# The expert selection of the first mixture: one-step selects, expert numbers read four at a time, the hidden biases by a one-hot product

## The chip, the cores and the metric

The kernel runs on one core of a Trainium2 chip. The core has five engines with an instruction stream each: TensorE (PE in the rows, matrix products; PEld is its weight load), VectorE (DVE), ScalarE (ACT), GpSimd (POOL) and SyncE (SP), which here only issues transfers. They meet through semaphores. An engine's queue also carries instructions that work on registers; the rows write them with a q, as DVEq. The metric is the device time of one execution in microseconds (us): 288.06 us is the median of three runs of the kernel before, 287.61 and 288.07 us the lowest and the highest.

## The reference, cut to what matters

The input is 8 images of 64 channels by 24 by 24 pixels. Two blocks follow each other. Each has a token mixer (in the first a 1x1 convolution, products of channel pairs and two more 1x1 convolutions; in the second a 3x3 convolution) and a mixture of experts. The change is in the mixture of the first block:

```python
logits = jnp.mean(x, axis=1) @ Wr + br                 # one row per IMAGE, 8 experts
routing_weights = softmax(logits)
scale = where(expected_loads > capacity, capacity / expected_loads, 1.0)
routing_weights = softmax(routing_weights * scale)
top_w, top_i = top_k(routing_weights, 2)               # 2 experts per image
top_w = softmax(top_w)
h = gelu(xf @ W1[e] + b1[e])                           # 64 -> 128
y = h @ W2[e] + b2[e]                                  # 128 -> 64
out = _layer_norm(sum over the 2 experts of top_w * y + x, gamma, beta)
```

Every pixel of an image goes to the same two experts, so the kernel finds 16 expert numbers (8 images times 2) and computes only those 16 experts' products.

## The kernel before

Channels lie on partitions. Images 0 to 3 are on partitions 0 to 63 (half 0) and images 4 to 7 on 64 to 127 (half 1), so that a pair p stands for the images p and 4 + p, and a tile of 128 partitions and 2304 columns is the whole batch. Nothing is scheduled at run time: the table `ORDER` lists, for each of PE, ACT and DVE, the steps in the order in which they are issued, and each step waits on semaphores for its operands. GpSimd and SyncE have their own short programs. The table `MIX0` says which weights stand where in one tile, `mix0`.

Around the change the run goes as follows. When the block's second normalization is done (`N` holds the normalized tokens), `router` on DVE works through a chain of small operations on 8 partitions, most of which wait for the one before (`then`). Between them PE multiplies small things (`route_logits`, `route_loads`, `route_picks`) and ACT takes exponentials. Semaphore `rt` counts DVE's steps; `RT_IDX` is the count at which the 16 expert numbers stand as integers in `picki`, on one partition. From there:

- `pick_w1` on DVE (L1229 to L1233) copies the chosen W1 (64 by 128) of half 0, and GpSimd (L992 to L996) that of half 1, into `w1sel`. Each copy needs its expert number in a register of its own engine: a load from `picki`, a pair of bound checks, an address computation, then the copy.
- `select` on ACT (L905 to L915) copies the chosen W2 with b1 as a 65th column into `w2b1sel`, and `select_scaled` (L917 to L926) multiplies it by the weight of the expert into `w2sel`; GpSimd does both for pairs 2 and 3 (L998 to L1011).
- The two weights per image come from a Tanh on ACT. DVE spreads them over experts and images (L1207 to L1212), PE sums them over 8 partitions (`weights`, L661 to L667), DVE copies the result to `pickb` and `wdT`, PE makes the mixed b2 from `wdT` (`bias`), and DVE copies it to `b2sel`.
- `hidden0 n` on PE (L689 to L705) is the product with W1 of pair p = n // 4 and expert k = n // 2 % 2, both halves; ACT then takes Gelu with b1 as bias (L934). `down0 p k` on PE (L707 to L718) is the product with W2, and DVE adds b2 and the input (L1239).

While PE waits in this stretch it runs matmuls whose results nobody reads: `warm n` (L529) and `unread n` (L519).

Of the kernel before, what the change touches and what calls it, by code (L numbers as in the profile page):

```python
# [11 lines left out]
EXP = 8  # L12
# [47 lines left out]
    "wr": EXP, "br": EXP, "iota": EXP, "eye8": 8, "diag": 16, "half": BATCH,  # L60
    "ones8": 128, "b2": CH, "gamma": 1, "beta": 1, "w1": EXP * F0, "w2b1": EXP * (CH + 1),
# [56 lines left out]
RT_SUM, RT_L1, RT_SOFT1, RT_PICKED, RT_L2, RT_IDX, RT_DIFF, RT_WD, RT_WB, RT_WDT, RT_B2 = 1, 3, 5, 11, 12, 13, 15, 21, 22, 23, 24  # L118
# [55 lines left out]
def second_mixture():  # L174
# [3 lines left out]
    for n in range(0, STEPS, 2):  # L178
# [12 lines left out]
        root 1 1, root 1 2, warm 2, spread 1 3, spread 1 4, unread 3, spread 1 5, warm 2, route_logits, warm 2, route_loads, warm 2, route_picks, warm 4,  # L191
        hidden0 0, weights, unread 5, hidden0 2, bias, down0 0 0, hidden0 4, down0 0 1, hidden0 6, down0 1 0, hidden0 8, down0 1 1, hidden0 10, root 2 0, down0 2 0, hidden0 12, down0 2 1, spread 2 0, spread 2 1, hidden0 14, spread 2 2,
# [10 lines left out]
        router, select 0, hidden0 0, select_scaled 0, hidden0 1, hidden0 2, hidden0 3, select 1, hidden0 4, hidden0 5, select_scaled 1, hidden0 6, hidden0 7,  # L203
# [36 lines left out]
def build(nc, x, early_in, mix0_in, late_in, gates_hbm, out):  # L240
# [4 lines left out]
    with ctx:  # L245
# [60 lines left out]
        picki = sb("picki", [1, BATCH * 2], I32)  # L306
        best8 = sb("best8", [8, EXP])
# [4 lines left out]
        w2b1sel = sb("w2b1sel", [128, 4 * PAIRS, CH + 1])  # L312
# [52 lines left out]
        sel_w1, sel_w1p, sel_w2, sel_b1 = sem("sel_w1"), sem("sel_w1p"), sem("sel_w2"), sem("sel_b1")  # L365
        sel_w2p, sel_b1p = sem("sel_w2p"), sem("sel_b1p")
# [35 lines left out]
        def shift_group(queue, landed, c, t, parts):  # L402
# [70 lines left out]
        def _(pe):  # L473
# [186 lines left out]

            def weights():  # L661

                pe.wait_ge(rt, RT_WD)
                pe.matmul(PS[:, 5, 32:48], M("ones8", 8), pickd[:, 1, :, :].rearrange("p b c -> p (b c)"),
                          start=True, stop=True)
                pe.matmul(PS[0:8, 5, 0:8], r8[:, 14, :], M("eye8", 8), start=True, stop=True,
                          skip_group_check=True).then_inc(rt_pe, 1)  # L667

            def bias():
# [3 lines left out]
                for half in range(2):  # L673
                    mm = pe.matmul(PS[64 * half:64 * half + 64, 5, 16:16 + PAIRS], M("b2", 8), wdT[:, PAIRS * half:PAIRS * half + PAIRS],
                                   start=True, stop=True, skip_group_check=True)
                mm.then_inc(rt_pe, 1)

            def hidden0(n):
# [4 lines left out]
                pe.wait_ge(sel_w1, 2 * p + k + 1)  # L683
                pe.wait_ge(sel_w1p, 2 * p + k + 1)
# [17 lines left out]
            def down0(p, k):  # L702

                pe.wait_ge(f0_act, 4 * p + 2 * k + 2)
                pe.wait_ge((sel_w2, sel_w2p)[p // 2], 2 * (2 * (p % 2) + 1) + k + 1)  # L705
# [83 lines left out]
            def down(q, g, b):  # L789
# [15 lines left out]
                for r in range(TEAM):  # L805
# [8 lines left out]
                    "route_picks": route_picks, "weights": weights, "bias": bias, "unread": unread, "warm": warm, "hidden0": hidden0,  # L814
# [8 lines left out]
        def _(act):  # L823
# [81 lines left out]
            def select(p):  # L905

                act.wait_ge(rt, RT_IDX)
                act.wait_ge(w2_less, 4)
                w2b1 = M("w2b1").rearrange("p (e n) -> p e n", e=EXP)
                for half in range(2):  # L910
                    b = PAIRS * half + p
# [545 lines left out]
```

## Time and profile before

| | kernel before |
|---|---|
| median of three runs | 288.06 us (287.61 to 288.07) |
| profiled execution | its span is 284.1 us, from the first to the last instruction; 3.96 us of the median lie around it |
| DVE busy | 157.7 us (56%), 363 instructions |
| ACT busy | 144.0 us (51%), 231 instructions |
| POOL busy | 34.0 us (12%), 75 instructions |
| granted TensorE clock | 1.000 of full speed over the span (full speed is the upper of its two levels, 2.4 GHz; the lower is 1.2 GHz) |

Of the profiled execution the span alone is recorded. Busy time doesn't count register instructions, waits or the issue of transfers. The stage of the change lies between 79 and 95 us. The profile's chain of waits starts at the last instruction and follows back, at each step, what released it; a stretch of that chain is a stretch in which any delay moves the end.

### The profile page before, as it was taken

The page shows a single profiled execution, that of the slowest core. Times are in us where ns is not written, and L with a number is a line of the kernel's source. Part 1 is how long each engine was busy: PE and PEld are TensorE (multiplying, and loading weights), DVE is VectorE, ACT ScalarE, POOL GpSimd, SP SyncE. Part 2 cuts the span into 40 slices and gives each one's busy share as a digit, 9 for nine tenths or more (in the row PEclk, how much of TensorE's full clock was granted, in tenths as well). Part 3 has the DMA queues.
Part 4 walks back from the last instruction along what each step waited for, and adds up shares of the span by engine and source line. Part 5 has one row for each costly group of instructions (what it writes and reads, how often), then busy time and mean ns, then how long its engine had stood idle before and what let it go on. Part 6 is the DMA issues. An engine that isn't in the chain of part 4 may idle for free.

```text
span 284.1 us, 6438 instructions
## 1 busy us (share of the span) xinstructions
PE 269.6 (95%) x2456; PEld 138.9 (49%) x2456; DVE 157.7 (56%) x363; ACT 144.0 (51%) x231; POOL 34.0 (12%) x75
## 2 busy tenths in 40 slices
PE   8899899999899898999989999999999999999993
PEld 6464333345664456657356434533444444444672
DVE  5576987886753375546735148473344444443444
ACT  3643343535368565056612445265555656666671
POOL 6224546300026100000000000000000000000000
PEclk9999999999999999999999999999999999999999
DMA  7726868670000000000029980000876900800010
GB/s 192 287 50 179 224 201 231 198 268 0 0 2 1 2 1 2 2 0 2 0 41 203 208 156 0 2 0 14 178 157 134 201 0 3 163 24 0 2 40 21
DMA packets 11566, 24.09 MB, mean 85 GB/s; under 512 B 2192, under 2 KB 4400, under 8 KB 11408
## 3 DMA queue, kind: packets, MB, share of 16 engines
q1 hardware_dynamic: 9808, 19.19, 27.5%
q0 software_dynamic: 1328, 3.84, 5.4%
q10 hardware_dynamic: 400, 0.66, 0.8%
q8 instruction: 20, 0.33, 0.5%
q14 instruction: 10, 0.08, 0.1%
HBM read 14.73 MB, written 1.33 MB: 57 GB/s over the span
## 4 chain that ended last, share of the span: by engine, by line
PE 82%; DVE 9%; issue 3%; ACT 3%; DVEq 1%; ACTq 0%
PE PS L785 22%; PE PS L808 22%; PE PS L740 6%; PE PS L615 5%; PE PS L511 5%; PE PS L567 3%; PE PS L545 3%; PE PS L713 2%; PE PS L695 2%; PE PS L519 2%; PE PS L604 2%; DVE h L1141 2%; PE PS L754 2%; PE PS L580 1%; DVE roots L1052 1%
## 5 line engine op out<-in xcount | busy, mean ns | idle before, releaser
L785 PE MATMUL PS<-N,late 64*64 64x512 f32 (+1 forms) x640 | 70.6, 550 | 0.0
L951 ACT ACTIVATE amp<-PS,late 128x1024 f32<-128x1024 f32 (+1 forms) x40 | 39.1, 1025 | 34.4 <-PE PS L785 34.4
L951 ACT ACTIVATE h<-PS,late 128x1024 f32<-128x1024 f32 (+1 forms) x40 | 39.1, 1025 | 29.4 <-PE PS L785 29.4
L785 PEld LDWEIGHTS PS<-N,late 64*64 64x64 f32 x640 | 26.1, 132 | 33.1 <-issue 32.1
L808 PE MATMUL PS<-amp,late 64*64 64x512 f32 (+1 forms) x320 | 35.3, 548 | 0.0
L808 PE MATMUL PS<-h,late 64*64 64x512 f32 (+1 forms) x320 | 35.0, 548 | 0.0
L1316 DVE SCALAR_TENSOR_TENSOR D<-PS,late,moved 128x512 f32<-128x512 f32 (+1 forms) x24 | 14.8, 657 | 28.5 <-PE PS L808 22.9
L1316 DVE SCALAR_TENSOR_TENSOR D<-PS,late,gB_odd 128x512 f32<-128x512 f32 x16 | 11.3, 747 | 28.9 <-PE PS L808 28.9
L1322 DVE TENSOR_TENSOR X<-D,X 128x512 f32<-128x512 f32 (+1 forms) x40 | 25.3, 633 | 2.1
L411 POOL DMA_DIRECT2D moved<-amp x40 | 19.7, 497 | 22.3 <-DMA moved<-amp 12.9
L849 ACT ACTIVATE Q<-PS 128x384 f32<-128x384 f32 x24 | 11.6, 489 | 20.9 <-PE PS L511 20.8
L808 PEld LDWEIGHTS PS<-h,late 64*64 64x64 f32 x320 | 13.8, 133 | 16.3 <-issue 15.6
L1141 DVE TENSOR_TENSOR h<-moved,amp 128x384 f32<-128x384 f32 x40 | 19.8, 546 | 3.2 <-PE PS L615 2.9
L808 PEld LDWEIGHTS PS<-amp,late 64*64 64x64 f32 x320 | 13.5, 133 | 15.7 <-issue 14.3
L615 PE MATMUL PS<-h,early 128*64 128x384 f32 x96 | 19.8, 507 | 1.2 <-DVE h L1141 1.0
L511 PE MATMUL PS<-X,early 128*128 128x384 f32 x48 | 19.7, 533 | 0.3 <-DVE N L1080 0.3
L740 PE MATMUL PS<-img,late 64*64 64x288 f32 x288 | 18.4, 404 | 0.6 <-issue 0.6
L567 PE MATMUL PS<-rows,stat_sel 96*128 96x128 f32 x90 | 14.3, 288 | 2.2 <-DVE yraw L1300 0.9
L567 PEld LDWEIGHTS PS<-rows,stat_sel 96*128 96x128 f32 x90 | 11.7, 190 | 8.1 <-issue 5.6
L740 PEld LDWEIGHTS PS<-img,late 64*64 64x64 f32 x288 | 11.8, 132 | 6.8 <-issue 2.0
L934 ACT ACTIVATE amp<-PS,w2b1sel 128x576 f32<-128x576 f32 x16 | 11.0, 734 | 5.0 <-PE PS L695 4.8
L874 ACT ACTIVATE amp<-PS,bnw 128x384 f32<-128x384 f32 x12 | 7.4, 665 | 11.9 <-PE PS L580 11.9
(154 smaller groups left out, 295.0 us busy)
## 6 DMA issues: line engine op xcount, KB each, us to landing
gB_odd<-gates_hbm SPq DMA_DIRECT2D x4, 1024.0 KB, 13.8
moved<-amp SPq DMA_DIRECT2D x40, 96.0 KB, 3.3
moved<-amp POOLq DMA_DIRECT2D x35, 96.0 KB, 3.0
moved<-gates_hbm SPq DMA_DIRECT2D x4, 512.0 KB, 7.4
moved<-gates_hbm SPq DMA_DIRECT2D x2, 1024.0 KB, 9.8
late<-late_in SPq DMA_DIRECT2D x1, 1852.0 KB, 7.6
moved<-gates_hbm SPq DMA_DIRECT2D x4, 256.0 KB, 5.6
mix<-mix_in SPq DMA_DIRECT2D x1, 897.0 KB, 8.9
```

The source lines that it names most:

```text
L411: queue.dma_start(moved[MID * s:MID * s + rows, n % SLOTS, :, :], amp[64 * (s // 2) + d:64 * (s // 2) + d + rows, c, :, :]).then_inc(lande ...
L511: pe.matmul(psum(ln_bank(i, c)), E("center"), X[:, chunk(c)], start=True, stop=True).then_inc(LN[i]["centered"], 1)
L567: mm = pe.matmul(PS[:, ln_bank(i, c), k * STAT:(k + 1) * STAT], stat_sel[:, cs.index(c), k], rows[:, ROWS_AT[i] + b, :], start=True, stop= ...
L615: mm = pe.matmul(PS[64 * half:64 * half + 64, Y_BANK[c % 2], 0:BANK], w, gram[:, 2 * (t % 2) + half, :], start=t == 0, stop=t == GT - 1, s ...
L740: mm = pe.matmul(PS[o:o + 64, 2 * CONV_PAIR[p] + j, 0:HALFPIX], w[q, tap, :], iv[q, j * ROWS + dy:j * ROWS + dy + ROWS, dx:dx + WD], start ...
L785: mm = pe.matmul(PS[64 * r:64 * r + 64, 2 * ring(n) + half, 0:w], L("w1")[rows, u:u + 64], N[rows, a:a + w], start=True, stop=True, skip_g ...
L808: mm = pe.matmul(PS[64 * half:64 * half + 64, down_bank(m) + r, 0:w], L("w2")[rows, u:u + CH], hid(n, half)[rows, 0:w], start=b == 0, stop ...
L849: act.activation(cols(Q, c), psum(ln_bank(i, c)), ACT.Square).then_inc(LN[i]["squared"], 1)
L951: act.activation(h2[n // 2 % 2][:, 2 * (n % 2):2 * (n % 2) + 2, 0:w], pair(ring(n), w), ACT.Gelu, bias=L("b1")[:, BLOCKS * g + b:BLOCKS * ...
L1141: ve.tensor_tensor(gram[:, 2 * (t % 2) + half, :], src, amp[:, c, half, :], ALU.mult).then_inc(gram_done, 1)
L1316: ve.scalar_tensor_tensor(out=tmp[r][:, 0:w], in0=PS[:, down_bank(m) + r, 0:w], scalar=L("b2")[:, e:e + 1], in1=gB[q % 2][:, e, 0:w], op0= ...
L1322: ve.tensor_tensor(X[:, a:a + w], tmp[r][:, 0:w], X[:, a:a + w], ALU.add).then_inc(o_add, 1)
```

## The change

The edits, in the order of the diff:

1. GpSimd copies all 16 chosen W1, in 16 copies of 64 partitions, in the order in which `hidden0` uses them; DVE and ACT copy none.
2. W2 is selected and multiplied by its weight in one DVE instruction (`pick_w2`, 16 of them). ACT's `select` and `select_scaled` and GpSimd's share go.
3. Each of DVE and GpSimd reads the expert numbers by four loads of four (`chosen`), and all 16 before its first select. `picki` is written in the order of use.
4. b1 becomes a table of its own, 8 by 128. DVE makes a one-hot of the expert numbers (`hot`, 8 by 16), and PE multiplies it with b1 (`first_bias`) into 16 columns, which DVE copies to `b1sel`. All Gelus of this mixture wait for that (`RT_B1`).
5. The one-hot also gives `wdT` (a product and a sum on DVE), where before two compares, a sum and a matmul gave it.
6. On PE `warm 4` ahead of `hidden0 0` becomes `warm 2, first_bias, warm 1`, and `unread 5` goes. `down0 0 0` waits for `b2sel` only ahead of its second half of columns.

```diff
@@ ORDER, PE
-        ... route_picks, warm 4,
-        hidden0 0, weights, unread 5, hidden0 2, bias, down0 0 0, ...
+        ... route_picks, warm 2, first_bias, warm 1,
+        hidden0 0, weights, hidden0 2, bias, down0 0 0, ...
@@ ORDER, ACT
-        router, select 0, hidden0 0, select_scaled 0, hidden0 1, hidden0 2, hidden0 3, select 1, hidden0 4, hidden0 5, select_scaled 1, hidden0 6, hidden0 7,
+        router, hidden0 0, hidden0 1, hidden0 2, hidden0 3, hidden0 4, hidden0 5, hidden0 6, hidden0 7,
@@ new, read by DVE and by GpSimd
+        def chosen(engine):
+            out = []
+            for n in range(0, 2 * BATCH, 4):
+                out += nc.values_load_multi_w_load_instructions(picki[0:1, n:n + 4], engines=(engine,), min_val=0, max_val=EXP - 1)[1]
+            return out
@@ PE
+            def first_bias():
+                pe.wait_ge(rt, RT_HOT)
+                pe.matmul(PS[:, 5, B1_AT:B1_AT + 2 * BATCH], M("b1", 8), hot[:, 0, :], start=True, stop=True, skip_group_check=True).then_inc(rt_pe, 1)
...
-                pe.wait_ge(sel_w1, 2 * p + k + 1)
-                pe.wait_ge(sel_w1p, 2 * p + k + 1)
+                pe.wait_ge(sel_w1, 2 * (2 * p + k) + 2)
...
-                        pe.wait_ge(rt, RT_B2)
+                        pe.wait_ge(rt, RT_HOT)
...
                 for j in range(2):
+                    if (p, k, j) == (0, 0, 1):
+                        pe.wait_ge(rt, RT_B2)
@@ ACT, hidden0
-                act.wait_ge((sel_b1, sel_b1p)[p // 2], 2 * (2 * (p % 2) + half) + k + 1)
+                act.wait_ge(rt, RT_B1)
@@ GpSimd
-                for k in range(2):
-                    e = pool.value_load(picki[0:1, 2 * b + k:2 * b + k + 1], min_val=0, max_val=EXP - 1)
-                    pool.tensor_copy(w1sel[64:128, p, k, :], w1[64:128, bass.ds(e, 1), :]).then_inc(sel_w1p, 1)
...
+            experts = chosen(mybir.EngineType.Pool)
             for p in range(PAIRS):
                 for k in range(2):
+                    for half in range(2):
+                        rows = slice(64 * half, 64 * half + 64)
+                        e = experts[2 * (2 * p + k) + half]
+                        pool.tensor_copy(w1sel[rows, p, k, :], w1[rows, bass.ds(e, 1), :]).then_inc(sel_w1, 1)
@@ DVE, router
+                then(ve.tensor_scalar(hot[:, 0, :], PS[0:8, 4, 16:32], M("mine", 8), None, ALU.is_equal))
+                assert step[rt.name] == RT_HOT
...
-                then(ve.tensor_copy(expert, expert8[:, 0:2]))
-                pick_w1(0, 0)
+                ve.wait_ge(rt_pe, 4)
+                then(ve.tensor_copy(b1sel[:, :], PS[:, 5, B1_AT:B1_AT + 2 * BATCH]))
+                assert step[rt.name] == RT_B1
+                experts = chosen(mybir.EngineType.DVE)
                 ve.wait_ge(rt_act, 3)
                 for k in range(2):
                     then(ve.tensor_scalar(pickv[:, 2 + k:3 + k], r8[:, 12, 1:2], (-0.5, 0.5)[k], 0.5, ALU.mult, ALU.add))
-                then(ve.tensor_scalar(r8[:, 15, :], M("iota", 8), expert[:, 0:1], weight[:, 0:1], ALU.is_equal, ALU.mult))
-                then(ve.tensor_scalar(r8[:, 14, :], M("iota", 8), expert[:, 1:2], weight[:, 1:2], ALU.is_equal, ALU.mult))
-                ve.tensor_tensor(pickd[:, 1, :, :], diag, weight.unsqueeze(1).to_broadcast(wide), ALU.mult)
-                then(ve.tensor_tensor(r8[:, 14, :], r8[:, 14, :], r8[:, 15, :], ALU.add))
+                then(ve.tensor_tensor(pickd[:, 1, :, :], diag, weight.unsqueeze(1).to_broadcast(wide), ALU.mult))
...
+                then(ve.tensor_tensor(hot[:, 1, :], hot[:, 0, :], pickb[0:8, :], ALU.mult))
+                then(ve.tensor_reduce(wdT[:, :], hot[:, 1, :].rearrange("p (b k) -> p b k", k=2), AX, ALU.add))
...
+            def pick_w2(experts, p):
...
+                        ve.tensor_scalar(w2sel[:, b, k, :], w2[:, bass.ds(e, 1), :], pickb[:, 2 * b + k:2 * b + k + 1], None, ALU.mult).then_inc(sel_w2, 1)
```

What now stands where, engine by engine. GpSimd's stream before, from the point at which `picki` is ready; a TENSOR_LOAD reads expert numbers into registers, an ISA is a register instruction (the rows of the trace below split them into FUSED_REGOPS and SEQ_ASSERT):

```order
L995 TENSOR_LOAD picki [waits rt,mix0_ld,img0]
L995 ISA x2
L996 ISA
L996 COPY w1sel<-mix 64x128
L995 TENSOR_LOAD picki
L995 ISA x2
L996 ISA
L996 COPY w1sel<-mix 64x128
```

The same place on GpSimd after the change:

```order
L418 TENSOR_LOAD picki [waits rt,mix0_ld,img0]
L418 ISA x8
L418 TENSOR_LOAD picki
L418 ISA x8
L418 TENSOR_LOAD picki
L418 ISA x8
L418 TENSOR_LOAD picki
L418 ISA x8
L988 ISA
L988 COPY w1sel<-mix 64x128
L988 ISA
```

Before, the first copy stood behind one load and three register instructions; now it stands behind four loads and 33 of them. Two instructions per number, the first being the compare of the bounds and the second the assertion, are as many as before.

DVE's stream before, at the step of `router` that follows the scaled difference of the two exponentials:

```order
L1204 CAST r<-expert 8x2 [waits rt]
L1232 TENSOR_LOAD picki [waits mix0_ld,rt]
L1232 ISA x2
L1233 ISA
L1233 COPY w1sel<-mix 64x128
L1208 TENSOR_SCALAR pickv<-r 8x1 [waits rt_act]
L1208 TENSOR_SCALAR pickv<-r 8x1 [waits rt]
```

The same place on DVE after the change:

```order
L1184 COPY b1sel<-PS 128x16 [waits rt_pe,rt]
L418 TENSOR_LOAD picki [waits rt]
L418 ISA x8
L418 TENSOR_LOAD picki
L418 ISA x8
L418 TENSOR_LOAD picki
L418 ISA x8
L418 TENSOR_LOAD picki
L418 ISA x8
L1189 TENSOR_SCALAR pickv<-r 8x1 [waits rt_act]
L1189 TENSOR_SCALAR pickv<-r 8x1 [waits rt]
```

All of DVE's register reads now stand between the copy of the biases and the first instruction of the weights (`pickv`).

PE's stream after the change, from the product that gives the expert numbers to the first `down0`:

```order
L666 MATMUL PS<-pickd,mix 128x16 [waits rt]
L537 MATMUL PS<-early,fill 128x256 [waits amp_done,first_ld,filled]
L537 MATMUL PS<-early,fill 128x256
L672 MATMUL PS<-hot,mix 128x16 [waits rt]
L537 MATMUL PS<-early,fill 128x256 [waits amp_done,first_ld,filled]
L705 MATMUL PS<-N,w1sel 128x288 [waits ln1_normed,sel_w1]
L705 MATMUL PS<-N,w1sel 128x288 x3
L677 MATMUL PS<-pickd,mix 128x16 [waits rt]
L705 MATMUL PS<-N,w1sel 128x288 [waits f0_act,ln1_normed,sel_w1]
L705 MATMUL PS<-N,w1sel 128x288 x3
L685 MATMUL PS<-wdT,mix 64x4 [waits w2_less,rt]
L685 MATMUL PS<-wdT,mix 64x4
```

Before, two more of the L537 kind (L529 there) stood ahead of the first product with W1, and five unread ones of 128 columns between the weights and the second.

## Rows read from the trace of the kernel before

**Rows 1.** The page's first part: busy us, share of the span, instructions.

```profile
PE 269.6 (95%) x2456; PEld 138.9 (49%) x2456; DVE 157.7 (56%) x363; ACT 144.0 (51%) x231; POOL 34.0 (12%) x75
```

**Rows 2.** Chain of waits, 70 to 135 us: start us, us, engine, tile, line.

```profile
79.65 0.17 DVE picki L1198
...
80.53 0.56 DVEq L1232
81.12 0.21 DVEq L1232
...
81.54 0.23 DVE w1sel L1233
...
81.81 1.24 PE PS L695 x8
...
83.50 1.31 PE PS L519 x10
...
86.24 0.17 DVE b2sel L1223
...
86.55 1.19 PE PS L713 x8
...
94.66 0.83 DVE D L1239
```

**Rows 3.** Stretches of the run: us, busy us (x) per engine, granted clock, DMA.

```profile
86.50:94.70 8.20, 8.15 (x58) 4.25 (x60) 1.79 (x6) 6.50 (x16) 5.56 (x16) 1.00 0.00 1
...
283.80:283.90 0.10, 0.00 (x0) 0.00 (x0) 0.00 (x0) 0.00 (x0) 0.00 (x0) 0.91 0.00 0
```

**Rows 4.** Lines L995 and L996, GpSimd: ns min/median/max, first and last start.

```profile
L995 POOLq TENSOR_LOAD <-picki x8: 281/287/507, 79.9 to 85.0; - x8
L995 POOLq FUSED_REGOPS  x8: 152/152/187, 80.5 to 85.3; - x8
L995 POOLq SEQ_ASSERT  x8: 18/18/32, 80.7 to 85.5; - x8
...
L996 POOLq FUSED_REGOPS  x8: 55/55/60, 80.8 to 85.5; - x8
L996 POOL COPY w1sel<-mix x8: 290/292/317, 80.9 to 85.7; 64x128 f32 x8
```

**Rows 5.** GpSimd in order of time: start us, us, line, op [idle before].

```profile
81.60 0.32 POOL L996 COPY w1sel<-mix 64x128 f32 x1 [0.41 <-issue]
...
85.67 0.29 POOL L996 COPY w1sel<-mix 64x128 f32 x1 [0.39 <-issue]
```

**Rows 6.** Lines L1232 and L1233, DVE's queue, the same columns.

```profile
L1232 DVEq TENSOR_LOAD <-picki x8: 298/302/555, 80.5 to 89.1; - x8
L1232 DVEq FUSED_REGOPS  x8: 190/190/206, 81.1 to 89.5; - x8
L1232 DVEq SEQ_ASSERT  x8: 23/23/35, 81.4 to 89.7; - x8
...
L1233 DVEq FUSED_REGOPS  x8: 69/69/69, 81.4 to 89.7; - x8
```

**Rows 7.** DVE in order of time, 79 to 84 us.

```profile
79.13 0.22 DVE L1195 TENSOR_SCALAR r<-best 8x8 f32<-8x8 f32 x1
...
80.03 0.27 DVE L1202 TENSOR_SCALAR r<-r 8x1 f32<-8x1 f32 x1
...
82.66 0.16 DVE L1211 TENSOR_TENSOR pickd<-mix,pickv 8x16 f32<-8x16 f32 x1
...
83.93 0.16 DVE L1216 COPY pickb<-PS 128x16 f32<-128x16 f32 x1
```

**Rows 8.** PE in order of time, 77 to 80 us and its end.

```profile
77.69 1.13 PE L529 MATMUL PS<-early,fill 128*128 128x256 f32 x4
79.15 0.39 PE L658 MATMUL PS<-pickd,mix 8*128 8x16 f32 x2 [0.33 <-DVE pickd L1193]
...
278.60 1.07 PE L808 MATMUL PS<-amp,late 64*64 64x256 f32 x16
```

More of the change, by code:

```diff
@@ L306, in build @@
         picki = sb("picki", [1, BATCH * 2], I32)
+        hot = sb("hot", [8, 2, BATCH * 2])
+        b1sel = sb("b1sel", [128, BATCH * 2])
         best8 = sb("best8", [8, EXP])
@@ L673, in bias @@
                 for half in range(2):
-                    mm = pe.matmul(PS[64 * half:64 * half + 64, 5, 16:16 + PAIRS], M("b2", 8), wdT[:, PAIRS * half:PAIRS * half + PAIRS],
+                    mm = pe.matmul(PS[64 * half:64 * half + 64, 5, B2_AT:B2_AT + PAIRS], M("b2", 8), wdT[:, PAIRS * half:PAIRS * half + PAIRS],
                                    start=True, stop=True, skip_group_check=True)
@@ L813, in _ @@
                     "products": products, "spread_l1": spread_l1, "fc": fc, "route_logits": route_logits, "route_loads": route_loads,
-                    "route_picks": route_picks, "weights": weights, "bias": bias, "unread": unread, "warm": warm, "hidden0": hidden0,
+                    "route_picks": route_picks, "first_bias": first_bias, "weights": weights, "bias": bias, "unread": unread, "warm": warm, "hidden0": hidden0,
                     "down0": down0, "conv": conv, "logits": logits, "turn_all": turn_all, "hidden": hidden,
@@ L903, in router @@
                 act.activation(r8[:, 12, 1:2], r8[:, 12, 0:1], ACT.Tanh, scale=0.5).then_inc(rt_act, 1)
[L905 to L911, printed above, removed]
-                    for k in range(2):
-                        n = 2 * (2 * p + half) + k
-                        e = act.value_load(picki[0:1, 2 * b + k:2 * b + k + 1], min_val=0, max_val=EXP - 1)
-                        act.activation(w2b1sel[:, n, :], w2b1[:, bass.ds(e, 1), :], ACT.Copy).then_inc(sel_b1, 1)
-            def select_scaled(p):
-                for half in range(2):
-                    b = PAIRS * half + p
-                    for k in range(2):
-                        n = 2 * (2 * p + half) + k
-                        act.wait_ge(sel_b1, n + 1)
-                        act.wait_ge(rt, RT_WB)
-                        wk = pickb[:, 2 * b + k:2 * b + k + 1]
-                        act.activation(w2sel[:, b, k, :], w2b1sel[:, n, 0:CH], ACT.Copy, scale=wk).then_inc(sel_w2, 1)
             def hidden0(n):
@@ L955, in _ @@
                     "amplify": amplify, "l1": l1,
-                    "products": products, "fc": fc, "router": router, "select": select, "select_scaled": select_scaled, "hidden0": hidden0, "gate": gate,
+                    "products": products, "fc": fc, "router": router, "hidden0": hidden0, "gate": gate,
                     "hidden": hidden}
@@ L1190, in router @@
                 wide = [8, BATCH, 2]
-                expert = r8[:, 13, 0:2]
                 weight = pickv[:, 2:4]
@@ L1213, in router @@
                 assert step[rt.name] == RT_WD
-                pick_w1(0, 1)
-                ve.wait_ge(rt_pe, 4)
-                then(ve.tensor_copy(pickb[:, :], PS[:, 5, 32:48]))
+                ve.wait_ge(rt_pe, 5)
+                then(ve.tensor_copy(pickb[:, :], PS[:, 5, WEIGHT_AT:WEIGHT_AT + 2 * BATCH]))
                 assert step[rt.name] == RT_WB
-                then(ve.tensor_copy(wdT[:, :], PS[0:8, 5, 0:8]))
+                then(ve.tensor_tensor(hot[:, 1, :], hot[:, 0, :], pickb[0:8, :], ALU.mult))
@@ L1219, in router @@
+                then(ve.tensor_reduce(wdT[:, :], hot[:, 1, :].rearrange("p (b k) -> p b k", k=2), AX, ALU.add))
                 assert step[rt.name] == RT_WDT
-                pick_w1(1, 0)
-                pick_w1(1, 1)
-                ve.wait_ge(rt_pe, 5)
-                then(ve.tensor_copy(b2sel[:, :], PS[:, 5, 16:16 + PAIRS]))
+                pick_w2(experts, 0)
+                ve.wait_ge(rt_pe, 6)
+                then(ve.tensor_copy(b2sel[:, :], PS[:, 5, B2_AT:B2_AT + PAIRS]))
                 assert step[rt.name] == RT_B2
-                for b in range(2, PAIRS):
-                    for k in range(2):
-                        pick_w1(b, k)
```

72 lines of the change are left out of this document (29 added, 43 removed).

## The prediction, made before the changed kernel ran

> **What bounds the kernel now.** I read the page's busy times first, then the chain of waits, then single lines of the stage, and last the stretches. PE is busy for 95% of the span [rows 1], so the end moves with PE wherever PE doesn't wait. In the stage of the change the chain leaves PE: it runs over DVE's expert numbers at 79.65, the register reads at 80.53 and 81.12, the first W1 copy at 81.54, the first product with W1 at 81.81, filling matmuls at 83.50, `b2sel` at 86.24 and the first `down0` at 86.55 [rows 2]. From there to 94.7 PE is busy 8.15 of 8.20 us [rows 3], and the next thing on the chain is DVE's sum at 94.66, which waits for PE [rows 2]. So two dates count: when PE may start `hidden0 0`, and when it is through `down0 0 0` (87.74, from 86.55 and 1.19). What ACT and GpSimd do behind the second date hides under PE; freeing them there earns nothing.
>
> **What a register read costs.** Before, one number on GpSimd takes a load of 287 ns (the first 507), a compare of 152, an assertion of 18, an address of 55 [rows 4]. Copies follow each other every 0.68 us (81.60 to 85.67, six steps) [rows 5]. The four durations are 0.51 us of it; 0.17 us is the handing over, about 0.03 between register instructions and 0.08 at the copy. On DVE the four are 302 (first 555), 190, 23 and 69 ns [rows 6]; the load ends at 81.09 and the compare starts at 81.12 [rows 2], again 0.03.
>
> The change saves 12 of 16 loads per engine, but not one compare or assertion, and all of them now stand ahead of the first select. Is the compare's time its own, or a wait for the loaded value, which the other three of a load would not have? The compare is 1.25 times as long on DVE as on GpSimd (190 to 152), the address instruction too (69 to 55), while the load is only 1.05 times (302 to 287) [rows 4, 6]. It scales as register work does, so I take it in full, 16 times. The load of four is not in the trace. From below it costs one load of one; from above four of them.
>
> **GpSimd.** Its load starts at 79.94 as now (79.9 in [rows 4]). Sum: loads 0.507 + 3 x 0.287 = 1.37; 16 x (0.152 + 0.018) = 2.72; 36 handings of 0.03 = 1.08. That ends at 85.11. Address and handing over add 0.17: first copy at 85.28. From then the engine sets the pace, 0.292 us a copy plus some 0.03, so the second starts at 85.60 and ends at 85.89, and `hidden0 0` starts at 85.93 instead of 81.81, 4.1 us late. Two copies every 0.64 us are faster than PE's 1.24 us a step [rows 2], so later W1 are never waited for.
>
> **DVE.** The expert numbers are there at 79.82 as now. `hot` (0.22, as the operation at 79.13 with one scalar from a tile [rows 7]) starts at 79.84, the reciprocal at 80.09, the difference at 80.28, and its 0.27 [rows 7] ends at 80.55. PE is in `warm 2` from 79.5 (79.15 and 0.39) for the 1.13 us of the row at 77.69; then `first_bias` at 80.6; its result is copied 0.50 us later, as 79.15 to 79.65 shows for the product of the same size [rows 2, 8]. Copy at 81.10, register reads from 81.30. The tanh has come by then. Loads 0.555 + 3 x 0.302 = 1.46; 16 x (0.190 + 0.023) = 3.41; 36 handings of 0.034 = 1.22: 6.09 us, to 87.39. Two steps for `pickv` (0.17 each), `pickd` at 87.80 (0.16 [rows 7]), PE's `weights` at 87.99, `pickb` copied at 88.50 (0.16 [rows 7]), product and sum of `wdT` 0.19 each with the copy's 0.16: `wdT` is there at 89.05.
>
> **PE.** `hidden0 0` runs 85.93 to 87.17, `weights` 87.99 to 88.38, `hidden0 2` to 89.6, `bias` to 89.8. The first half of `down0 0 0` starts at 89.85, when two W2 are selected. For the operation that selects and scales, the nearest rows are 0.22 us (one scalar, 8 columns) and 0.27 us (two scalars) [rows 7]; I take 0.25, four from 89.2 to 90.2. Behind them DVE copies `b2sel` (90.25 to 90.41), the second half of `down0 0 0` starts at 90.46 and ends at 91.05. Against 87.74 that is 3.3 us late. The 12 further selects, 3 us of DVE, lie under the 8 us of PE. The cut of fillers (1.31 us at 83.50 [rows 2]) removes work from a time in which PE would wait anyway, the larger first weight transfer is long landed, and one-hot, `first_bias` and `b1sel` are in the sum. Nothing behind gives the 3.3 us back, since PE leads from there on. The profiled span would be 284.1 + 3.3 = 287.4 us; with the 3.96 us between span and median, **291.4 us**. If selecting costs 0.2 or 0.3 us instead of 0.25, the sum moves by 0.2 us either way; with the handing over, 290.6 to 292.3 us is this case's own range.
>
> **Rivals.**
>
> *The clock falls in the new gap.* PE would be empty from 81.5 (80.6, 0.39 for `first_bias`, half of 1.13 for `warm 1`) to 85.93, 4.4 us. In the trace PE's last matmul ends at 279.67 (278.60 and 1.07) [rows 8], and the granted clock leaves 1.00 for its lower level, 1.2 GHz, at about 283.85 [rows 3]: 4.2 us empty before it fell. The nearest case, and it says that the gap could just reach it. No row shows how long the level would stay. If `hidden0 0` through `down0 0 0` run at half rate, their 1.24, 0.39, 1.24, 0.3 and 1.19 us double; `hidden0 0` ends at 88.4, `weights` at 89.2, `hidden0 2` at 91.7, `down0 0 0` at some 94.2: 6.4 us late, 294.5 us; if the clock is back after half of that, about 293. Against it: the small matmuls until 81.5 and a gap that only just reaches the length. The Trainium skill, "TensorE: Matmul & The Clock Gate", Part 1 (The HAM clock gate), says that an idle TensorE is throttled to half rate and that activity, not the programmer, releases it. By that rule the gap is the danger; the trace agrees with its 4.2 us at the end of the run.
>
> *Checks are cheap.* If only the first compare of a load takes long, and even that no longer than an address (55 and 69 ns), GpSimd wins 16 x 0.097 = 1.55 us and DVE 16 x 0.121 = 1.94. `hidden0 0` starts at 84.4, DVE is through at 85.45, `down0 0 0` ends at 89.1: 1.4 us late, 289.4 us. The scaling of 1.25 speaks against it.
>
> *Four numbers cost four loads.* 12 x 0.287 and 12 x 0.302 us more: at most 3.6 us on top, 295.0 us; halfway 293.2. That a load's time hardly changes from engine to engine (302 to 287) hints at a fixed trip, which speaks against it.
>
> *The other side: the reads vanish, faster.* Place: DVE's reads between `b1sel` and `pickv`. The way from DVE's last read to the end of `down0 0 0` is 91.05 - 87.39 = 3.66 us, so parity with 87.74 needs it at 84.1, 2.8 us after 81.30. Loads and their handings take 1.6 of these, which leaves 0.075 us a number; less than an assertion and two handings (0.09). Only if compare and assertion cost next to nothing does it tip; at nothing DVE is through at 82.9 and `down0 0 0` at 86.55, 1.2 us early: 286.9 us. No row points there.
>
> **How the numbers follow.** 291.4 us as summed, 0.50. Clock falls (293 to 294.5), 0.20. Checks cheap, 0.12. Loads of four dear, 0.08. Reads vanish or something unseen makes it faster, 0.07; in between, no change, 0.03. The range reaches from the cheap checks to the fallen clock, 289.1 to 294.7 us, and leaves out the faster case and the dearest loads. About 0.2% is what a measurement of this kernel can tell from no change: over 0.2% faster 0.07, within 0.03, over 0.2% slower 0.90.
>
> **What the changed profile would show.** Four loads per engine at `chosen`, each with four compares and assertions of 152 and 190 ns, 5.2 us on GpSimd from 79.9 and 6.1 us on DVE from 81.3; the first W1 copy near 85.3; PE idle some 4.4 us ahead of `hidden0 0` and released by GpSimd; idle again, 0.8 us, ahead of `weights`, released by DVE; `down0 0 0` through at 91; no gap of PE in the 7 us behind it; the granted clock 1.00 throughout. Wrong would be a first copy before 84, a compare of some 60 ns, a load of four near 1 us, a clock below 1.00 between 84 and 94, or a time of PE behind `down0 0 0` shorter than before.

## The result, and the profile of the changed kernel

The changed kernel took 294.31 us (median of 4 runs, 292.05 to 295.5) beside 288.03 us for the kernel before (4 runs, 287.61 to 288.07): a ratio of 1.0216, 95% interval 1.0169 to 1.0263, so slower, by 6.3 us where 3.3 were forecast. In the comparisons below three executions count for no ratio, because they were over 1.5% slower than the fastest of their kernel: 291.33 and 290.43 us of the kernel before, and 686.62 us of e9_before_nochecks. The direction and the range held; the case called likeliest did not occur alone. The delay that was summed and the fall of the clock, which the prediction had as a rival at 0.20, came together.

The profile's page of the changed kernel; below the busy times ([rows 1] are those of the kernel before) the granted TensorE clock in 40 slices of the span:

```profile
span 290.2 us, 6345 instructions
...
PE 270.4 (93%) x2444; PEld 138.0 (48%) x2444; DVE 158.6 (55%) x370; ACT 140.6 (48%) x215; POOL 30.7 (11%) x67
...
PEclk9999999999995999999999999999999999999998
```

PE has 12 matmuls fewer than before and yet 0.8 us more busy time. The 5 in the thirteenth slice (87.1 to 94.3 us) says why: there the clock stood at about half. PE in order of time (start us, us, line, operation, shapes, count, idle before and its releaser):

```profile
79.24 0.39 PE L666 MATMUL PS<-pickd,mix 8*128 8x16 f32 x2 [0.33 <-DVE pickd L1169]
...
80.94 0.70 PE L537 MATMUL PS<-early,fill 128*128 128x256 f32 x2
86.20 2.01 PE L705 MATMUL PS<-N,w1sel 64*128 64x288 f32 x8 [4.56 <-POOL w1sel L988]
88.14 0.60 PE L677 MATMUL PS<-pickd,mix 8*128 8x16 f32 x2
89.26 2.29 PE L705 MATMUL PS<-N,w1sel 64*128 64x288 f32 x8 [0.52 <-ACT amp L924]
91.48 0.38 PE L685 MATMUL PS<-wdT,mix 8*64 8x4 f32 x4
91.78 1.95 PE L725 MATMUL PS<-amp,w2sel 128*64 128x288 f32 x8
93.66 1.24 PE L705 MATMUL PS<-N,w1sel 64*128 64x288 f32 x8
```

The same time by stretches (stretch, its us, busy us of PE, PEld, DVE, ACT and POOL, granted clock, DMA share, GB/s):

```profile
84.00:86.00 2.00, 0.00 (x0) 0.00 (x0) 0.00 (x0) 0.00 (x0) 0.43 (x2) 1.00 0.00 0
...
86.50:88.00 1.50, 1.50 (x8) 0.69 (x4) 0.37 (x3) 0.00 (x0) 1.21 (x5) 0.51 0.00 0
88.00:92.00 4.00, 3.48 (x18) 2.27 (x18) 1.47 (x9) 1.82 (x3) 2.59 (x9) 0.50 0.01 2
...
93.50:95.00 1.50, 1.50 (x12) 0.86 (x12) 0.77 (x5) 0.07 (x1) 0.00 (x0) 1.00 0.00 0
```

How to read it: the product that gives the expert numbers stands at 79.24. PE is empty for 4.56 us, and GpSimd's copy (L988) ends that. `hidden0 0` starts at 86.20 and takes 2.01 us where it took 1.24 [rows 2]; `hidden0 2` takes 2.29, `down0 0 0` 1.95 for 1.19. The clock is 1.00 until about 86.5, at its lower level (1.2 GHz) from there to about 93.4, and back at 2.4 GHz behind that. To separate delay and clock, one measure is used that what happens elsewhere in the run doesn't touch: **the way**, from the start of the product that gives the expert numbers to the start of the matmuls behind `down0 0 0`. (The rows have that start 0.07 us ahead of the end of `down0 0 0`, as durations of neighbours overlap by so much.) In the kernel before that start is this row:

```profile
87.67 1.24 PE L695 MATMUL PS<-N,w1sel 64*128 64x288 f32 x8
```

So before the way was 8.52 us (79.15 [rows 8] to 87.67); after it is 14.42 (79.24 to 93.66). That is 5.90 us of the 6.3.

The reads themselves, by kind (ns min/median/max, first and last start us), to be set beside [rows 4, 6]:

```profile
L418 POOLq TENSOR_LOAD <-picki x4: 324/326/529, 80.0 to 84.1; - x4
L418 POOLq FUSED_REGOPS  x16: 147/147/182, 80.6 to 85.1; - x16
L418 POOLq SEQ_ASSERT  x16: 18/18/32, 80.8 to 85.3; - x16
L418 DVEq TENSOR_LOAD <-picki x4: 339/346/601, 81.3 to 86.1; - x4
L418 DVEq FUSED_REGOPS  x16: 183/183/206, 82.0 to 87.3; - x16
...
L1212 DVE TENSOR_SCALAR w2sel<-mix,pickb x16: 242/248/286, 89.8 to 94.0; 128x64 f32 x16
```

A load of four numbers takes 326 ns where one took 287, on DVE 346 where one took 302. The compare keeps its time, 16 times on each engine. That ended two rivals at once (cheap checks, dear loads of four). What stayed open was how the 5.9 us divide between reads and clock, which part of the reads is to blame, and whether the rest of the change is worth anything without them.

### The profile page after: what moved, and what is told of

Read it like the earlier page. It is cut to its first block, busy times and chain, and to the rows that moved or that the text cites. A ratio compares the mean times of both kernels' runs of the same rounds, so it can differ in the third digit from the quotient of the medians.

```text
span 290.2 us, 6345 instructions
## 1 busy us (share of the span) xinstructions
PE 270.4 (93%) x2444; PEld 138.0 (48%) x2444; DVE 158.6 (55%) x370; ACT 140.6 (48%) x215; POOL 30.7 (11%) x67
## 3 DMA queue, kind: packets, MB, share of 16 engines
HBM read 14.79 MB, written 1.33 MB: 56 GB/s over the span
## 4 chain that ended last, share of the span: by engine, by line
PE 79%; DVE 8%; issue 4%; ACT 4%; DMA 2%; POOLq 2%; DVEq 0%; ACTq 0%; POOL 0%
PE PS L797 22%; PE PS L820 22%; PE PS L752 6%; PE PS L623 5%; PE PS L519 4%; PE PS L575 3%; PE PS L705 3%; PE PS L553 3%; PE PS L725 3%; DMA X<-x_in 2%; PE PS L612 2%; PE PS L766 1%; DVE h L1118 1%; PE PS L588 1%; POOLq L418 1%
## 5 line engine op out<-in xcount | busy, mean ns | idle before, releaser
L519 PE MATMUL PS<-X,early 128*128 128x384 f32 x48 | 19.0, 511 | 1.3 <-DMA X<-x_in 0.8
L924 ACT ACTIVATE amp<-PS,b1sel 128x576 f32<-128x576 f32 x16 | 11.0, 735 | 16.6 <-PE PS L705 16.6
L705 PE MATMUL PS<-N,w1sel 64*128 64x288 f32 x64 | 11.7, 493 | 5.1 <-POOL w1sel L988 4.6
```

The source lines that it names most:

```text
L519: pe.matmul(psum(ln_bank(i, c)), E("center"), X[:, chunk(c)], start=True, stop=True).then_inc(LN[i]["centered"], 1)
L705: mm = pe.matmul(PS[:, 2 * hidden0_pair(n + half) + j, 0:HALFPIX], w1sel[q, p, k, :], N[q, a:a + HALFPIX], start=True, stop=True)
```

## The experiments

Of each the short edit, what was expected of it, and the result follow. "The way" is as above.

### The clock taken out of it: e1_fill

```diff
@@ ORDER, PE (of the changed kernel)
-        route_picks, warm 2, first_bias, warm 1,
+        route_picks, warm 2, first_bias, warm 9,
```

> The changed kernel with nine filling steps instead of one between first_bias and hidden0 0 (18 matmuls instead of 2, about 5.1 us at 0.57 us a step), so that PE is never empty there. Theory A: the reads of 16 numbers cost 3.3 to 3.6 us by themselves and the rest of the loss is the fallen clock. Then the granted clock stays 1.00 from 84 to 94 us, hidden0 0 starts at 86.2 as in the changed kernel, down0 0 0 ends at 91.2 to 91.4 instead of 93.73, and the time is 291.2 to 291.8 us. Rival B: the clock had nothing to do with it (PE waits for its inputs anyway): within 0.5 us of the changed kernel's profiled span.

PE of this kernel in order of time, the same columns:

```profile
82.81 4.15 PE L537 MATMUL PS<-early,fill 128*128 128x256 f32 x18
88.06 1.24 PE L705 MATMUL PS<-N,w1sel 64*128 64x288 f32 x8 [1.10 <-POOL w1sel L988]
90.00 0.39 PE L677 MATMUL PS<-pickd,mix 8*128 8x16 f32 x2 [0.69 <-DVE pickd L1190]
90.33 1.24 PE L705 MATMUL PS<-N,w1sel 64*128 64x288 f32 x8
...
92.16 1.19 PE L725 MATMUL PS<-amp,w2sel 128*64 128x288 f32 x8 [0.38 <-issue]
93.28 1.24 PE L705 MATMUL PS<-N,w1sel 64*128 64x288 f32 x8
```

It took 291.82 us (4 runs), beside 288.11 for the kernel before: 1.0142 (1.0070 to 1.0214). `hidden0 0` still comes 6.95 us behind the product (88.06 less 81.11), since GpSimd is no earlier, but it takes 1.24 us again and the way is 12.17 us (81.11 to 93.28). So of the 5.90 us the reads, with all else that the change moved, cost 12.17 - 8.52 = 3.65 and the clock 14.42 - 12.17 = 2.25. The clock's part can be summed from the rows above: 0.77 + 0.21 + 1.05 + 0.10 + 0.76 = 2.89 us of longer matmuls, less the 0.69 and 0.38 of idle time that they ate, plus 0.52 of a new one (the wait for ACT's Gelu), 2.34, which is as near to 2.25 as overlapping durations allow. The medians agree: 294.31 less 291.82 is 2.49 us.

### Fewer reads ahead of the first select: e2_fours and e8_fours_interleaved

The first reads the four numbers of a pair right ahead of the selects of that pair (DVE's first four right behind `pickd`), with all checks, on both engines:

```diff
@@ GpSimd
-            experts = chosen(mybir.EngineType.Pool)
             for p in range(PAIRS):
+                experts = chosen_four(mybir.EngineType.Pool, p)
@@ DVE, router
-                experts = chosen(mybir.EngineType.DVE)
...
+                first = chosen_four(mybir.EngineType.DVE, 0)
...
                 for p in range(1, PAIRS):
-                    pick_w2(experts, p)
+                    pick_w2(chosen_four(mybir.EngineType.DVE, p), p)
```

> The changed kernel, but each engine reads four numbers, uses them in its four selects, and reads the next four; DVE's first read stands behind the step that releases PE's weights. Same number of loads, compares and assertions. Theory A (what costs is that all 16 reads stand ahead of the first select): GpSimd's first copy at 81.7, hidden0 0 at 82.3, down0 0 0 through at 86.5 (87.74 in the kernel before), clock 1.00, 286.7 us. Rival C (other parts of the change cost the time: one GpSimd doing all W1, the one-hot and its matmul, fewer fillers): down0 0 0 still later than 89, time over 289.

It took 292.43 us (4 runs), 1.0187 (1.0108 to 1.0266): a miss by far. The way was short, 7.93 us (81.23 to 89.16), as hoped; the time went elsewhere. PE of this kernel in order of time:

```profile
96.10 2.19 PE L722 MATMUL PS<-amp,w2sel 128*64 128x288 f32 x8 [3.40 <-DVE D L1215]
```

DVE of the same kernel in order of time:

```profile
89.98 1.05 DVE L1209 TENSOR_SCALAR w2sel<-mix,pickb 128x64 f32 x4 [1.66 <-issue]
...
94.48 0.74 DVE L1209 TENSOR_SCALAR w2sel<-mix,pickb 128x64 f32 x4 [1.32 <-issue]
95.14 0.81 DVE L1215 SCALAR_TENSOR_TENSOR D<-PS,b2sel,N 128x576 f32<-128x576 f32 x1
```

The stretch behind PE's gap, the granted clock third from the end:

```profile
96.00:98.00 2.00, 1.90 (x8) 0.85 (x8) 0.00 (x0) 0.00 (x0) 0.00 (x0) 0.50 0.00 0
```

DVE works through its list in order. Its sum `D` of the first pair frees the bank that `down0 1 0` writes, and it stood behind three more reads (the "issue" idle of 1.3 to 1.7 us each) and the 12 selects. PE waited 3.40 us for it, and the clock fell within that gap, 3.0 us into it. The profiled execution had lost some 2 us before the stage as well, in a stretch at the lower clock that began at about 65 us, where no edit reaches: its product of the expert numbers starts at 81.23 for 79.15. The second kernel lays the sums of pair 0 and 1 between them, with nothing else changed:

```diff
@@ ORDER, DVE (of e2_fours)
-        router, down0 0 1, down0 1 1,
+        router, read 1, select 1, down0 0 1, read 2, select 2, read 3, down0 1 1, select 3,
```

> Reads in fours next to their use, with all bound checks, as in e2_fours, but DVE's first sum (D of pair 0, for which down0 1 0 waits) stands between the selects of pair 1 and the read for pair 2, and the second ahead of the selects of pair 3. Theory A: e2_fours lost behind down0 0 0 only because its first sum stood behind twelve selects and three reads; here down0 0 0 is through at d 8.0 and PE has no gap over 0.5 us until 95 us, no clock fall there, 0.6 us under the kernel before, 287.4 us. Rival: the reads on DVE (7 us in this stage) keep PE waiting elsewhere, a gap over 1 us again, time at or over the kernel before.

PE of this kernel, from the first W1 product on:

```profile
84.00 1.24 PE L702 MATMUL PS<-N,w1sel 64*128 64x288 f32 x8 [0.75 <-POOL w1sel L985]
...
86.27 1.24 PE L702 MATMUL PS<-N,w1sel 64*128 64x288 f32 x8 [0.71 <-POOL w1sel L985]
...
88.77 1.24 PE L702 MATMUL PS<-N,w1sel 64*128 64x288 f32 x8
```

It took 287.42 us (10 runs) beside 287.42: 0.9998 (0.9962 to 1.0034). The way is 7.93 us again (80.84 to 88.77), 0.59 shorter than before, and no gap follows in the 7 us behind. All 16 compares and assertions per engine are still there; only where they stand is different. The 0.59 us of way didn't show as time, within the 0.36% that the interval reaches. So the loss of the change is not the work of reading but that 16 reads stand in a row ahead of the first select.

### The checks left out: e3_nochecks, e5_fours_nochecks, e9_before_nochecks

All three leave out the bound checks of the expert numbers (compare and assertion); the first is otherwise the changed kernel, the second e2_fours, the third the kernel before.

```diff
-                out += nc.values_load_multi_w_load_instructions(picki[0:1, n:n + 4], engines=(engine,), min_val=0, max_val=EXP - 1)[1]
+                out += nc.values_load_multi_w_load_instructions(picki[0:1, n:n + 4], engines=(engine,), min_val=0, max_val=EXP - 1, skip_runtime_bounds_check_because="...")[1]
```

> The changed kernel with the bound checks of the reads left out (the numbers come from an index search over 8 values): per engine four loads ahead of the selects, no compare and no assertion. Theory A: of GpSimd's 5.4 us and DVE's 6.2 us ahead of the first use, only the loads stay, 1.7 and 1.8 us; hidden0 0 at 82.4, pickv at 83.1, down0 0 0 through at 86.6, 286.9 us, clock 1.00. Rival D (the compare's time is a wait for the loaded value, and moves to the address instruction): the address instructions grow by the compares' 0.15 us each, 16 x 0.15 us stay on GpSimd, hidden0 0 at 82.7 with copies 0.4 us apart, and the W1 copies pace PE.

> Reads in fours next to their use as in e2_fours, and without bound checks as in e3_nochecks. Theory A: first copy at 80.7, hidden0 0 right behind the fillers at 81.6, down0 0 0 through at 85.9, 286.2 us, some 2 us under the kernel before. Rival: the two remedies remove the same wait, so that together they give no more than the better one alone (286.7).

> The kernel before without the bound checks of its 32 reads; selects, biases and fillers as before. Theory A (the change is worth something of its own once its reads are cheap): first W1 copy 0.25 us earlier, d 8.3, 0.3 us under the kernel before, 287.8 us, and 1.2 us behind e5_fours_nochecks. Rival (all the gain of e3 and e5 comes from the missing checks): d near 7.1 and the time of e5_fours_nochecks.

| kernel | way, us (from, to) | median, us (runs) | ratio to before, 95% |
|---|---|---|---|
| before | 8.52 (79.15, 87.67) | 288.11 and 287.42 (19 and 19) | |
| e3_nochecks | 8.01 (78.98, 86.99) | 286.59 (10) | 0.9973 (0.9937 to 1.0009) |
| e5_fours_nochecks | 7.10 (79.09, 86.19) | 286.32 (10) | 0.9973 (0.9927 to 1.0019) |
| e9_before_nochecks | 8.21 (81.27, 89.48) | 288.09 (10) | 1.0003 (0.9978 to 1.0029) |

The first two stand beside the 288.11 us, the third beside the 287.42.

Without the checks the changed kernel is 4.2 us of way shorter than with them and without the fallen clock (12.17 to 8.01): the compares and assertions, with the handing over from one to the next, are the cost. The four loads of each engine stay and cost as much as before. The address computation keeps its 55 and 69 ns too, so the compare's time was its own and not a wait for the loaded value that would have moved there. The first product with W1, in PE's order of time, of e3_nochecks:

```profile
82.22 1.24 PE L705 MATMUL PS<-N,w1sel 64*128 64x288 f32 x8 [0.84 <-POOL w1sel L988]
```

The same row of e5_fours_nochecks, where PE doesn't wait for it any more:

```profile
81.42 1.24 PE L702 MATMUL PS<-N,w1sel 64*128 64x288 f32 x8
```

The first is 3.24 us behind its product of the expert numbers (78.98), the second 2.33 (79.09); in the changed kernel it was 6.96.

The kernel before gains 0.31 us of way and nothing measurable of time by losing its checks: only one read stood ahead of its first product with W1, and without the check that product starts right behind the fillers. Beside it, with no checks on either side, the change with reads by four is worth 8.21 - 7.10 = 1.11 us of way. PE of e9_before_nochecks shows where:

```profile
83.62 1.24 PE L699 MATMUL PS<-N,w1sel 64*128 64x288 f32 x8
...
85.24 1.38 PE L523 MATMUL PS<-fill 128*128 128x128 f32 x10
86.55 1.24 PE L699 MATMUL PS<-N,w1sel 64*128 64x288 f32 x8
...
88.36 1.19 PE L717 MATMUL PS<-amp,w2sel 128*64 128x288 f32 x8 [0.35 <-DVE b2sel L1227]
```

`hidden0 0` starts equally long behind the product of the expert numbers (2.35 us here, 2.33 in e5_fours_nochecks), `hidden0 2` 0.68 us later (5.28 to 4.60) and `down0 0 0` 1.10 later (7.09 to 5.99). The first 0.68 us go with the second product for `wdT` and the `unread 5` that stand in PE's list here and that the change took out; the other 0.42 stand at the wait for `b2sel` (0.35 us idle), which the change put ahead of the second half of `down0 0 0` only. So a good part of the 1.11 us is edit 6. The prediction had put the cut of fillers at nothing because PE would wait there anyway; with the late reads it did, with early ones it doesn't. How much the one-step selects and the one-hot bring was not taken apart. The whole is smaller than what 16 checks in a row take.

### Each engine alone: e4_pool_nochecks, e6_dve_nochecks

The first leaves the checks out on GpSimd only and adds 32 unread matmuls (`unread 16`) behind `hidden0 0`, so that PE isn't empty while it waits for DVE; the second leaves them out on DVE only, with the fillers of e1_fill.

```diff
@@ e4_pool_nochecks, ORDER, PE
-        hidden0 0, weights, hidden0 2,
+        hidden0 0, unread 16, weights, hidden0 2,
@@ chosen (e6 with DVE in the place of Pool)
+                why = {"skip_runtime_bounds_check_because": "..."} if engine == mybir.EngineType.Pool else {}
```

> The changed kernel with the bound checks left out on GpSimd alone, and 32 filling matmuls between hidden0 0 and weights so that the clock stays up. d is the time from the start of the product that gives the expert numbers to the end of down0 0 0: 8.6 us before, 14.5 changed, 12.2 with fillers, 8.0 without any checks. Theory A (GpSimd's and DVE's reads lie beside each other, and DVE's set the end): hidden0 0 starts 3.2 us after that product instead of 7.0, but pickv at 8.3 as in the changed kernel, d is 12.0. Rival E (the delays add up, or GpSimd's is the one that counts): d near 10 or 8.5.

> The changed kernel with the bound checks left out on DVE alone, fillers ahead of hidden0 0 as in e1_fill. Theory A: hidden0 0 at 7.0 us, weights right behind it at 8.2, hidden0 2 2.3 us behind hidden0 0 (it waits for ACT's Gelu, as in all runs so far), d 11.7 to 11.9. So GpSimd's reads alone hold down0 0 0 nearly as long as both. Rival: only DVE's count, d 8.5 to 9.

PE of e4_pool_nochecks:

```profile
84.14 1.24 PE L706 MATMUL PS<-N,w1sel 64*128 64x288 f32 x8 [0.85 <-POOL w1sel L989]
85.31 3.84 PE L528 MATMUL PS<-fill 128*128 128x128 f32 x32
89.79 0.39 PE L678 MATMUL PS<-pickd,mix 8*128 8x16 f32 x2 [0.64 <-DVE pickd L1191]
```

PE of e6_dve_nochecks:

```profile
87.01 1.24 PE L706 MATMUL PS<-N,w1sel 64*128 64x288 f32 x8 [1.11 <-POOL w1sel L989]
```

The ways are 11.95 us (80.89 to 92.84) and 11.76 (80.05 to 91.81), as expected: relieving one engine alone gives 0.2 or 0.4 of 12.17 us. In the first, `hidden0 0` starts 3.7 us earlier (3.25 behind the product instead of 6.95) and PE then waits for DVE's `pickd`. In the second DVE is early, but its numbers wait in PE's queue behind `hidden0 0`, which waits for GpSimd. So each engine alone holds the way nearly as long as both; the prediction's two separate sums had said so. There is one execution of each, 291.29 and 290.2 us beside a median of 287.42, too few for a ratio.

### How much filling keeps the clock: e11_half_fill

```diff
-        route_picks, warm 2, first_bias, warm 1,
+        route_picks, warm 2, first_bias, warm 5,
```

> The changed kernel with five filling steps instead of one ahead of hidden0 0, so that PE is empty there for 2.4 us instead of 4.6. d (from the start of the product that gives the expert numbers to the end of down0 0 0) is 14.5 us in the changed kernel and 12.2 with nine steps. Theory A (a shorter empty stretch leaves the clock up): clock 1.00 from 80 to 95 us and d 12.2. Rival F (any gap of over 2 us lets it fall; e2_fours fell after one of 3.4): the clock at its lower level and d between 12.5 and 14.5.

PE of this kernel in order of time:

```profile
81.27 2.43 PE L537 MATMUL PS<-early,fill 128*128 128x256 f32 x10
86.53 2.29 PE L705 MATMUL PS<-N,w1sel 64*128 64x288 f32 x8 [2.83 <-POOL w1sel L988]
```

The same kernel by stretches:

```profile
82.00:86.00 4.00, 1.70 (x8) 1.14 (x6) 0.00 (x0) 0.00 (x0) 0.16 (x1) 1.00 0.00 0
86.00:88.00 2.00, 1.47 (x6) 1.18 (x8) 0.11 (x1) 0.00 (x0) 1.65 (x7) 0.51 0.00 0
...
92.00:96.00 4.00, 4.00 (x20) 2.25 (x20) 2.21 (x13) 1.37 (x2) 0.00 (x0) 0.50 0.00 0
```

The theory that a gap of 2.8 us is too short for the clock to fall missed. It fell at 86.0, with PE empty since 83.70, and stayed low until 96.3: 10.2 us, longer than behind the 4.56 us gap of the changed kernel (6.8). The way was 14.92 us (79.57 to 94.49), and the single run took 295.31 us beside 287.69. Half of the filling was no protection; in its one run the damage was greater than with little filling. How often either outcome comes was not measured.

### The best version again: e5_again

The kernel of e5_fours_nochecks, without the bound checks, run 12 times more.

> The kernel of e5_fours_nochecks again (its text differs by an empty line), for a tighter interval. Its d was 7.1 us against 8.6 of the kernel before, so theory A expects 1.5 us less: ratio 0.9948. Rival: a saving of this size is lost in what executions differ by anyway (the arrival of the inputs, stretches at the lower clock): ratio 1.000, interval around it.

It took 287.27 us (12 runs) beside 287.69 (17 runs): 0.9991 (0.9958 to 1.0025), a miss by 1.1 us; the expected 0.9948 lies outside the interval. The way was 7.10 us to the hundredth, so the stage did what was expected. The rest of the run didn't. PE of this kernel near 146 us:

```profile
144.80 0.85 PE L572 MATMUL PS<-rows,stat_sel 96*128 96x128 f32 x6 [0.85 <-DVE yraw L1276]
146.06 0.52 PE L572 MATMUL PS<-rows,stat_sel 96*128 96x128 f32 x3 [0.41 <-DVE img L1075]
```

The clock there, by stretches:

```profile
145.50:146.00 0.50, 0.15 (x2) 0.01 (x1) 0.50 (x2) 0.00 (x0) 0.00 (x0) 1.00 0.25 52
...
146.50:147.00 0.50, 0.50 (x5) 0.31 (x8) 0.38 (x1) 0.00 (x0) 0.00 (x0) 0.52 0.19 41
```

The clock fell at 146.5, after two short gaps (0.85 and 0.41 us) with small matmuls between, and stayed low 3.4 us, in a stage that no edit touches. The kernel before has the same two gaps in its profiled execution (0.86 and 0.41 us) and kept its clock. In 9 of the 12 executions of this kernel the mean clock was 0.996 or lower, in 5 of 17 of the kernel before. Taken with the other executions on record it is 15 of 22 of this kernel and 16 of 55 of the kernel before, a difference that chance would rarely make. Why this kernel should lose its clock more often is open. Among the executions whose mean clock was 0.999 or 1.000 its median is 285.64 us (7 of them) and that of the kernel before 286.93 (39): 1.3 us less, about the 1.42 us of way that it saves (8.52 to 7.10). This sorting was made after the results were seen, so it is a reading and not a test: the shorter way seems to arrive as time where the clock stays, and to be lost where it falls. Over all executions no version was shown to beat the kernel before.

## Why the prediction was right and where it was wrong

**The sum of the reads held, with 0.34 us missing.** It gave 91.05 - 79.15 = 11.90 us up to the end of `down0 0 0`; to the same end e1_fill, with a clock that stays, has 12.24 (92.16 and 1.19, less 81.11). Counted from the product of the expert numbers, GpSimd's first copy came at 6.27 us for 6.13 and DVE's `pickv` at 8.32 for 8.24. For the load of four the value taken was "From below it costs one load of one"; each was 0.04 us dearer, and the compares, 5 and 7 ns shorter than taken, gave about 0.1 us of that back. Most of what is missing lies behind `pickv`, on DVE, here in e1_fill:

```profile
90.89 0.28 DVE L1195 TENSOR_TENSOR hot<-hot,pickb 8x16 f32<-8x16 f32 x1 [0.22 <-DVE pickb L1193]
```

The product with `hot` waits 0.22 us behind the copy and takes 0.28, where wait and product were put at 0.19 together. `wdT` was there at 10.26 us for 9.90, and `down0 0 0` started at 11.05 for 10.70. The choice to count the compare in full, because it scales with the engine as register work does, was the decisive one and was right: 147 and 183 ns each, 32 times. PE was idle 4.56 us for 4.4, released by GpSimd, as said; the select was 0.248 us for 0.25.

**The step that failed is the last of the sum: what PE does once the copy is there.** It ran `hidden0 0` to `down0 0 0` at full clock, and under "What the changed profile would show" stands "the granted clock 1.00 throughout". It was 0.50 for 6.8 us. The rival that says so had the mechanism and the place, and its time is near: `down0 0 0` through at some 94.2 (measured 93.73), 294.5 us (measured 294.31). That it is so near is in part luck: its 3.3 us for the reads are 3.65, its 3.1 for the clock are 2.25, and the way comes to 5.90 us late for 6.4. What weighed against it was "a gap that only just reaches the length". The 4.2 us at the end of the run was read as the idle time that the clock needs. It was one case, not a bound: in e11_half_fill it fell 2.3 us after PE had gone idle, in e2_fours 3.0, in the changed kernel 4.9 us after, when PE was 0.3 us at work again. All four executions of the changed kernel have a mean clock of 0.977 to 0.984, those of e1_fill 0.994 to 1.000, so here the fall is the rule. A forecast of 4.4 us of empty PE, beside a single case of 4.2, should have had the fallen clock as its likeliest case. The Trainium skill, "TensorE: Matmul & The Clock Gate", Part 1 (The HAM clock gate), says that an idle TensorE goes back to half rate, and that the point at which its clock changes isn't tied to the kernel's start, so that one kernel differs from run to run. The rows agree with the first: 0.50 in the stretches from 86.5 on. The falls 2.3, 3.0 and 4.9 us behind the last matmul fit the second, but they are of three kernels; from one execution to another of one kernel only the mean clock was recorded.

**The rival's details.** It had the low level hold until about 94.2 or half of that. The level came only after 86.5, so the first two matmuls of `hidden0 0` ran fast, and held to 93.4; the 2.25 us are less than its 3.1 (6.4 less 3.3) for that reason, and because slower matmuls took up 1.07 us of idle time that PE had anyway.

**The idle ahead of `weights`** (0.8 us forecast) is 0.69 us in e1_fill; in the changed kernel it is gone under the stretched `hidden0 0`. In its place stands one that the prediction lacked: `hidden0 2` waits for ACT's Gelu of `hidden0 0`, and wherever it is not held up by other things it starts 2.27 us behind `hidden0 0` (84.39 to 86.66 in e2_fours, 84.00 to 86.27 in e8_fours_interleaved). The row of the latter names GpSimd as the releaser, but the four copies that `hidden0 2` needs had ended at 84.64 (83.31 and 1.33); the changed kernel's row names ACT. This is read from the rows, no run took the wait away. With late reads and a full clock this costs nothing (e1_fill has no idle time there); in the kernels with early reads PE is idle 0.7 us for it.

**"no gap of PE in the 7 us behind it" held**: from 93.66 to 100 us PE is never idle in the changed kernel. No run shows a gain from freeing GpSimd and ACT. That the 12 further selects "lie under the 8 us of PE" held too, but narrowly: with 3 reads among them DVE was late by 3.4 us (e2_fours).

**"With the 3.96 us between span and median"** was wrong in kind. The executions have 1.8 us outside their span (292.05 less 290.2; 294.31 less 292.5), those of e9_before_nochecks 2.2. The other 2.2 us are most likely that the profiled execution of before was a quick one: executions of one kernel spread from 286.0 to 291.3 us. It cost nothing in the forecast, as the same base stood on both sides, but 0.2% is finer than 10 runs of this kernel can tell: the intervals of e8_fours_interleaved and e9_before_nochecks reach 0.25 to 0.36% to each side.

**Rivals that fell**: cheap checks (the compare keeps 147 and 183 ns in all 16 places), dear loads of four, and the reads that vanish.

**The parts together.** The checks in a row cost 4.16 us of way (12.17 to 8.01) and the rest of the change gives 0.51 back (8.52 to 8.01): 3.65. The clock adds 2.25. That is the 5.90; the remaining 0.4 us of the measured 6.3 have no row of their own and are less than executions of one kernel differ by.

## What to carry to other kernels

Count the register reads with their checks one by one, at the place where they stand ahead of the first use: batching the load saves loads, not compares, and reading everything first turns a short wait into a long one on every engine that does so. Read only what the next steps need, and then look at what else stands behind those reads in the same queue. Where an edit leaves TensorE empty for as long as here (2.8 to 4.6 us in the three kernels whose clock fell behind a gap), take the fallen clock as the expected case and add its price to the delay: the two are no alternatives.

## What the runs showed of the hardware

- A load of four numbers into registers costs 326 ns on GpSimd and 346 on DVE, one costs 287 and 302. The Trainium skill, "Runtime: NRT & Kernel Launch", section "Instruction fetch mechanics", puts such a load at about 200 ns for each register, even in bulk, for loads from HBM. The load from on-chip memory here doesn't behave like that: three more registers added 39 and 44 ns in all.
- The bound checks, not the loads, are the price of an expert number: 16 of them are 4.16 us of the way (12.17 to 8.01), 0.26 us each with the handing over, while a number's quarter of a load is 0.08 us.
- Behind a gap of PE the clock stayed low for 6.8 us in one kernel (4.56 us gap) and 10.2 in another (2.83 us gap), and 3.4 in e2_fours (3.40 us gap): a shorter gap didn't always mean a shorter loss. PE was at work again in most of the low time (3.48 of 4.00 us from 88 to 92 in the changed kernel), and the clock was still low.
- The clock also falls where PE has hardly a gap: in e5_again at 146.5 us, and in e1_fill at about 64.7 us, where small matmuls ran with hardly one ahead (0.24 us), each time for 3.4 us. The kernel before has the same gaps in its profiled execution and kept its clock. PE of e1_fill there:

```profile
64.21 1.31 PE L575 MATMUL PS<-rows,stat_sel 96*128 96x128 f32 x6
```

The same time of e1_fill by stretches:

```profile
64.00:66.00 2.00, 2.00 (x11) 1.67 (x11) 2.00 (x9) 1.42 (x2) 0.00 (x0) 0.68 0.00 0
66.00:68.00 2.00, 2.00 (x5) 1.03 (x4) 0.12 (x2) 0.00 (x0) 0.00 (x0) 0.50 0.00 0
```

PE counts as busy 2.00 of 2.00 us there while its clock is halved; a busy share near 1 says nothing of the clock, which has to be read in its own column.
